# Stage a's attention in two score passes with row maxima fed back into the stack, and the feed-forward down product one tile later

**Profile.** How to read it: one execution, slowest core, us unless ns; L and a number is a source line. 1 busy time by engine, 2 the same in 40 slices (tenths; PEclk the granted TensorE clock), 3 DMA queues, 4 the chain that set the end, 5 groups by cost and what they waited for, 6 DMA issues and landing times. The chain is left out here.

```text
span 4062.6 us, 97872 instructions
## 1 busy us (share of the span) xinstructions
PE 3628.4 (89%) x29218; PEld 2386.0 (59%) x29218; DVE 3235.7 (80%) x9034; ACT 2181.8 (54%) x4615; POOL 919.5 (23%) x955
## 2 busy tenths in 40 slices
PE   4888888888988799999599999999999998899998
PEld 2455555555555566666366666666666666566666
DVE  7788888888887687876488878888888887777786
ACT  3566665665665333333376666666666665333333
POOL 3333333333331112221111111111111110121211
PEclk8999999999999899999799999999999999899999
DMA  4445344435333111111533333333223331111111
GB/s 95 83 93 101 74 90 100 81 77 109 80 75 66 37 44 41 44 41 39 145 70 69 71 67 71 59 59 64 59 59 71 70 63 36 32 46 42 43 44 36
DMA packets 268227, 268.89 MB, mean 66 GB/s; under 512 B 23760, under 2 KB 257104, under 8 KB 267856
## 3 DMA queue, kind: packets, MB, share of 16 engines
q1 hardware_dynamic: 257616, 247.62, 28.3%
q10 hardware_dynamic: 10240, 16.79, 1.7%
HBM read 163.65 MB, written 83.89 MB: 61 GB/s over the span
## 5 line engine op out<-in xcount | busy, mean ns | idle before, releaser
L597 DVE CUSTOM_DVE_ANT_0 b_biased<-b_s_ps,b_table 128x512 f32<-128x512 f32 x1024 | 692.4, 684 | 193.9 <-PE b_s_ps L851 179.7
L745 ACT ACTIVATE b_probs<-b_t_ps 128x512 f32<-128x512 f32 x1024 | 610.3, 596 | 428.0 <-PE b_t_ps L861 428.0
L861 PE MATMUL b_t_ps<-b_flip,b_shifted 128*128 128x128 f32 x4096 | 635.7, 279 | 0.7 <-DVE b_shifted L608 0.4
L861 PEld LDWEIGHTS b_t_ps<-b_flip,b_shifted 128*128 128x128 f32 x4096 | 528.6, 144 | 119.1 <-DVE b_shifted L608 18.6
L745 ACT ACTIVATE a_probs<-a_t_ps 128x128 f32<-128x128 f32 (+3 forms) x1024 | 441.4, 436 | 259.0 <-PE a_t_ps L861 238.8
L597 DVE CUSTOM_DVE_ANT_0 a_biased<-a_s_ps,a_table 128x128 f32<-128x128 f32 (+3 forms) x1024 | 487.3, 485 | 101.5 <-PE a_s_ps L851 45.2
L861 PE MATMUL a_t_ps<-ident,a_shifted 128*128 128x128 f32 x2560 | 471.0, 283 | 99.2 <-DVE a_shifted L608 93.1
L851 PE MATMUL b_s_ps<-b_k_stack,b_q_stack 96*128 96x512 bf16 x1024 | 406.0, 397 | 75.8 <-issue 50.6
L1355 PE MATMUL f_down<-wd_t,f_h_t 128*128 128x256 f32 x1536 | 368.9, 390 | 88.6 <-ACT f_h_t L1292 88.6
L608 DVE TENSOR_SCALAR b_shifted<-b_biased,b_top 128x512 f32<-128x512 f32 x768 | 433.3, 564 | 0.0
L861 PEld LDWEIGHTS a_t_ps<-ident,a_shifted 128*128 128x128 f32 x2560 | 297.3, 142 | 220.4 <-DVE a_shifted L608 119.7
(11 more groups left out here) (162 smaller groups left out, 5627.8 us busy)
## 6 DMA issues: line engine op xcount, KB each, us to landing
qk_parts<-a_parts SPq DMA_DIRECT2D x64, 384.0 KB, 2.6
a_q_stack<-qk_parts SPq DMA_DIRECT2D x192, 128.0 KB, 4.3
a_k_stack<-qk_parts SPq DMA_DIRECT2D x192, 128.0 KB, 4.3
qk_parts<-b_parts SPq DMA_DIRECT2D x64, 384.0 KB, 2.5
b_q_stack<-qk_parts SPq DMA_DIRECT2D x192, 128.0 KB, 4.1
b_k_stack<-qk_parts SPq DMA_DIRECT2D x192, 128.0 KB, 4.6
a_swapped<-a_plain ACTq DMA_DIRECT2D x128, 128.0 KB, 2.3
a_x_in<-in_x SPq DMA_DIRECT2D x16, 512.0 KB, 4.7
```

The lines of the kernel that those rows point to most:

```text
L597: dve.tensor_tensor_reduce(out=biased[:, n % RING, 0:keys], in0=s_ps[n % RING][:, 0:keys], in1=table[:, 0 if rotary else head, first:first ...
L745: act.activation(probs[:, u % 2, m % G, 0:keys // P, :], t_ps[m % 2][:, 0:keys].rearrange("p (k q) -> p k q", q=P), ACT.Exp, scale=-1.0 if ...
L861: ins = pe.transpose(t_ps[m % 2][:, k * P:(k + 1) * P], shifted[:, m % RING, k * P:(k + 1) * P], (ident if rotary else flip)[:, :])
```

**Old kernel.**

| | before |
|---|---|
| median of 3 runs | 4082.59 us (4075.32 to 4083.95) |
| profiled execution | 4064.41 us, span 4062.6 us |
| PE busy | 3628.4 us (89%) |
| DVE busy | 3235.7 us (80%) |
| ACT busy | 2181.8 us (54%) |
| POOL busy | 919.5 us (23%) |
| DMA | 268.89 MB, mean 66 GB/s |

**Computes.**

```python
# stage a: 16 heads of 16 channels
q, k = apply_rope(heads(xn @ Wq + bq)), apply_rope(heads(xn @ Wk + bk))
scores = einsum('bhid,bhjd->bhij', q, k) / sqrt(16)
scores = scores * mask + (1.0 - mask) * -1e9          # mask: lower triangle
out = einsum('bhij,bhjd->bhid', softmax(scores), v)
a_out = x + (out.reshape(B, L, D) @ Wo + bo)
# f1 and f2: every operand rounded to FP4 (E2M1) in blocks of 16
h = silu(fp4(x) @ fp4(w_gate).T) * (fp4(x) @ fp4(w_up).T)
f_out = fp4(h) @ fp4(w_down).T
x = x + layer(layernorm(x))                            # each of the four layers
```

**Patch.** A new function, `causal_attention`, takes the place of `attention` for stage a; `attention` still computes stage b. It works on groups of four heads, 16 slots each, 64 slots a sequence. The first pass computes the masked scores, queries on partitions, for their row maxima alone: after each score product a second bf16 product (identity times a triangle of -4e9) adds the mask in PSUM. The maxima are split in three bf16 parts, turned by TensorE, copied with sign -1 by ScalarE, and one transfer of the sync engine writes these 12 rows below the 96 rows of the q stack, broadcast over the four heads; the k stack has a 0/1 pattern in those rows. The second pass, 28 slots behind the first, computes keys on partitions with 108 rows, so that the product is the score less its maximum, already transposed; ScalarE takes the exponential out of PSUM, GpSimd zeroes the upper half of the diagonal tiles, and one product per head and key tile covers all its queries. Nothing is shifted or transposed in SBUF any more. All transfers are issued by the sync engine, the pair swaps too, and stacks are held and loaded per group of four heads.

In both feed-forward layers the down product moves from three slots back to four, between the two gate and up halves, ahead of the transposes; the copies of the transposed tile move behind the second silu; the addition of the residual moves ahead of `h_round` and `h_magnitude`.

```diff
+FIRST_PASS = (tuple((3, (j,)) for j in range(G)) + tuple((2, (j,)) for j in range(G))
+              + ((1, (0, 1)), (1, (2, 3)), (0, (0, 1)), (0, (2, 3))))
+SECOND_PASS = FIRST_PASS[0:10] + ((0, (0, 1, 2, 3)),)
+FIRST_RING, SECOND_RING = 3, 3
+TOP_AT = 16
+TOP_TURN_AT, TOP_STORE_AT = 18, 19
+SECOND_LAG = 28
+TOP_ROWS = KROWS + G * NPART
...
+            def store_top(b, g):
+
+                sp.wait_ge(top_copied, at(b, NG, g + 1))
+                sp.sem_inc(dma_gate, 1)
+                sp.dma_start(q_stack[g % NG][KROWS:TOP_ROWS, :, :],
+                             top_rows[:, :].unsqueeze(1).to_broadcast([G * NPART, G, L])).then_inc(top_stored, 16)
...
+            def row_max(b, g, i):
...
+                dve.wait_ge(scored, at(b, NG * NF, n + 1))
+                dve.tensor_reduce(out=top[:, g % 2, c, heads[0]:heads[-1] + 1],
+                                  in_=first_ps[n % FIRST_RING][:, 0:len(heads) * keys]
+                                  .rearrange("p (j k) -> p j k", k=keys), op=ALU.max, axis=AX.X).then_inc(maxed, 1)
...
+            def exps(b, g, i):
...
+                act.activation(probs[k][:, heads[0]:heads[-1] + 1, :],
+                               second_ps[second_bank(n)][:, 0:len(heads) * queries]
+                               .rearrange("p (j q) -> p j q", q=queries), ACT.Exp, scale=SCALE).then_inc(exps_done, 1)
...
+            def score(b, g, i):
...
+                for e, j in enumerate(heads):
+                    pe.matmul(out[:, e * keys:(e + 1) * keys], q_stack[g][0:KROWS, j, c * P:(c + 1) * P],
+                              k_stack[g][0:KROWS, j, 0:keys], start=True, stop=False)
+                    ins = pe.matmul(out[:, (e + 1) * keys - P:(e + 1) * keys], ident_bf[:, :], later_bf[:, :],
+                                    start=False, stop=True)
+                ins.then_inc(scored, 1)
...
+            def score_again(b, g, i):
...
+                if i == 0:
+                    pe.wait_ge(top_stored, at(b, 16 * NG, 16 * (g + 1)))
+                since(pe, exps_done, at(b, NG * NS, n - second_back(n) + 1))
+                for e, j in enumerate(heads):
+                    ins = pe.matmul(second_ps[second_bank(n)][:, e * queries:(e + 1) * queries],
+                                    k_stack[g % NG][:, j, k * P:(k + 1) * P], q_stack[g % NG][:, j, k * P:L],
+                                    start=True, stop=True)
+                ins.then_inc(rescored, 1)
...
+            def weigh(b, g, k, more):
...
+                for j in range(G):
+                    ins = pe.matmul(o_ps[VW * j:VW * (j + 1), k * P:L], values[:, k, g % NG * G + j, :],
+                                    probs[k][:, j, :], start=(k == 0), stop=(k == NT - 1), tile_position=(0, VW * j))
+                ins.then_inc(pv_done, 1)
...
                 if tile_in(t):
                     gate_up(t, c, 0)
-                if tile_in(t - 3):
-                    turn_h(t - 3, 1 - c)
+                if tile_in(t - 4):
+                    down(t - 4)
                 if tile_in(t):
                     gate_up(t, c, 1)
                 if tile_in(t - 3):
-                    down(t - 3)
+                    turn_h(t - 3, 1 - c)
                 if pair_in(i + 1):
                     turn_z(i + 1, c)
...
-        attention(nc, "a", True, io["x"], x1, scratch, ident,
...
+        causal_attention(nc, "a", io["x"], x1, scratch, ident,
```

More of the change, by code:

```diff
@@ L41 @@
 K_PARTS = (0, 1, 0, 1, 2, 0)
-SLOTS = len(Q_PARTS)
-KROWS = SLOTS * DH
-LOADS = 16 * 2 * SLOTS
+STACKED = len(Q_PARTS)
+KROWS = STACKED * DH
+LOADS = 16 * 2 * STACKED
 RING = 4
@@ L974, in _ @@
             bodies(pe, body)
+TILE_SLOTS = 16
+SLOTS = TILE_SLOTS * (H // G)
+FIRST_PASS = (tuple((3, (j,)) for j in range(G)) + tuple((2, (j,)) for j in range(G))
+              + ((1, (0, 1)), (1, (2, 3)), (0, (0, 1)), (0, (2, 3))))
+SECOND_PASS = FIRST_PASS[0:10] + ((0, (0, 1, 2, 3)),)
+FIRST_AT = (0, 1, 3, 4, 6, 7, 8, 10, 11, 12, 14, 15)
+SECOND_AT = (0, 1, 3, 4, 6, 7, 8, 10, 11, 12, 14)
+FIRST_RING, SECOND_RING = 3, 3
+NF, NS = len(FIRST_PASS), len(SECOND_PASS)
+TOP_AT = 16
+TOP_TURN_AT, TOP_STORE_AT = 18, 19
@@ new lines @@
+SECOND_LAG = 28
+MASK_AT = (34, 40, 42, 44)
+WEIGH_AT = (43, 43, 47, 47)
+O_COPY_AT, O_TURN_AT, UNIT_AT = 48, 53, 54
+STATS_AT, APPLY_AT, SCALE_AT = (1, 7), (6, 12), (5, 11)
+USES = (("item", 3, 64), ("turn", None, 5), ("z", 0, 17), ("z", 1, 19), ("turn", None, 21), ("item", 0, 24),
+        ("item", 1, 32), ("turn", None, 37), ("heads", 0, 40), ("heads", 1, 42), ("out", 0, 45), ("out", 1, 48),
+        ("turn", None, 53), ("item", 2, 56), ("v", 0, 59), ("v", 1, 62))
+USE_AT = {(kind, n): s for kind, n, s in USES if kind != "turn"}
@@ new lines, with second_bank, second_back @@
+RESIDUAL_AT, TAKE_AT = 50, 52
+PLACE_AT = (1, 4, 20, 36)
+SWAP, SINE, ROTATE, HIGH, REST, MIDDLE, LOW, SAVE = 1, 7, 8, 10, 11, 13, 14, 16
+LOAD_AT = ((48, 52, 54, 56), (60, 62, 64, 68), (80, 84, 86, 88), (92, 94, 96, 100))
+X_STORE_AT = 51
+CAUSAL_TAIL = 52
+TOP_ROWS = KROWS + G * NPART
+GROUP_LOADS = 16 * 2 * STACKED
+def second_bank(n):
+    return n % (NS * (H // G)) % SECOND_RING
+def second_back(n):
+    return next(d for d in range(1, 2 * SECOND_RING) if second_bank(n - d) == second_bank(n))
@@ L1041, in run @@
         def run(eng, slot):
-            for t in range(4):
+            for t in range(6):
                 slot(t, t % 2, t // 2)
-            with eng.Fori(2, pairs - 3) as i:
+            with eng.Fori(3, pairs - 3) as i:
                 for c in range(2):
                     slot(2 * i + c, c, i)
-            for t in range(2 * (pairs - 3), NTOK + 3):
+            for t in range(2 * (pairs - 3), NTOK + 4):
                 slot(t, t % 2, t // 2)
@@ L1079, in slot @@
             def slot(t, c, i):
-                if tile_in(t - 3):
-                    sp.wait_ge(added, t - 2)
+                if tile_in(t - 4):
+                    sp.wait_ge(added, t - 3)
                     sp.sem_inc(dma_gate, 1)
-                    sp.dma_start(dst_tile[t - 3, :, :], x_out[:, 1 - c, :]).then_inc(stored[1 - c], 16)
-                    if tile_in(t - 1):
-                        sp.dma_start(x_res[:, 1 - c, :], src_tile[t - 1, :, :]).then_inc(res_loaded[1 - c], 16)
+                    sp.dma_start(dst_tile[t - 4, :, :], x_out[:, c, :]).then_inc(stored[c], 16)
+                    if tile_in(t - 2):
+                        sp.dma_start(x_res[:, c, :], src_tile[t - 2, :, :]).then_inc(res_loaded[c], 16)
                 if c == 1 and pair_in(i + 3):
@@ L1240, in slot @@
                         h_product(t, c, i, 1)
+                    if tile_in(t - 4):
+                        add_down(t - 4, c, i - 2)
                     if pair_in(i - 1):
                         h_round(i - 1)
-                    if tile_in(t - 3):
-                        add_down(t - 3, 1, i - 2)
                     if pair_in(i + 2):
@@ L1253, in slot @@
                         h_product(t, c, i, 1)
+                    if tile_in(t - 4):
+                        add_down(t - 4, c, i - 2)
+                    if tile_in(t):
                         h_magnitude(i)
-                    if tile_in(t - 3):
-                        add_down(t - 3, 0, i - 1)
             run(dve, slot)
@@ L1307, in slot @@
                     z_apply(i + 2)
-                if tile_in(t - 3):
-                    h_copy(t - 3)
                 if tile_in(t):
@@ L1313, in slot @@
                     z_abs(i + 2)
+                if tile_in(t - 3):
+                    h_copy(t - 3)
                 if pair_in(i + 1):
@@ L1383, in build @@
         wd_t = ctx.enter_context(nc.sbuf_tensor("wd_t", [P, FT, D], FP32))
-        attention(nc, "a", True, io["x"], x1, scratch, ident,
[L1385 to L1388, removed]
+        causal_attention(nc, "a", io["x"], x1, scratch, ident,
+                         {k: io["a_w" + k] for k in ("q", "k", "v", "o")},
+                         {k: io["a_" + k] for k in ("bq", "bk", "gamma", "beta")},
+                         {"bv": io["a_bv"], "bo": io["a_bo"], "cos": io["cos"], "sin": io["sin"]},
+                         ((io["w_gate"], io["w_up"], io["w_down"]), wgu_t, wd_t))
         feed_forward(nc, "f1", x1, x2, ident, wgu_t, wd_t)
```

633 lines of the change are left out of this document (added).

**Forecast.** The prediction took TensorE and VectorE together to bind stage a, and TensorE's wait for ScalarE's copy to cost the feed-forward layers time. 4083 less 198 (stage a) less 60 (feed-forward) gave about 3825 us, between 3720 and 3950.

**Effect.** Change in run time: -3.6%.

| | before | after |
|---|---|---|
| median (4 runs each) | 4078.95 us | 3933.59 us |
| ratio, 95% interval | | 0.9643 [0.9626, 0.9661] |
| profiled execution, its span | 4064.41 us, 4062.6 us | 3935.60 us, 3933.9 us |
| PE, DVE, ACT, POOL busy | 3628, 3236, 2182, 920 us | 3452, 2963, 1971, 1040 us |

The kernel became 145 us faster. A stretch ends where VectorE begins the last residual addition of its sequence or layer; 3.3 us follow the last one in both. A pair is the time from one `f_h_q` of VectorE (one pair of tiles) to the next in the steady part of a layer.

A forecast was written before the change was run, and what follows sets the result against it.

The forecast's parts named there:

- its 13 us a sequence: Stage a's steady loop: from 75 to about 62 us a sequence, times 16, 208 us off.
- a count of transposes in 200 us: Stage a before: 427 transposes in 200 us at 160 a sequence, so 2.67 sequences, 75 us each.
- about 57 forecast: Stage a after: TensorE's work a sequence comes to about 57 us, from 67 us.
- about 52 forecast: Stage a after: VectorE's work, 29 us of maxima and some 23 of norms, biases and splitting, about 52 us a sequence.
- 17 us on the second pass and the mask products: Stage a, TensorE's added work a sequence: about 10 us for the second score products, 7 for 64 mask products.
- the 24 to 29 us counted for them: Stage a: removing the transposes, 78.1 us of merged time, takes some 24 to 29 us a sequence off TensorE.
- TensorE and VectorE as binding together: Stage a before: both engines set the pace, 178.7 and 176.2 us busy of 200.
- The waits that the forecast left to TensorE: Stage a after: some waits stay, so a sequence takes about 62 us with TensorE at about 57.
- The filling and draining: Stage a's start and end: both get longer and cost about 10 us of the 208 gained.
- the feed-forward one: Both feed-forward layers: the later down product removes TensorE's wait for ScalarE's copy, up to 85 us, 60 counted.
- The rival that was named: Stage a: queued maxima's transfer holds 64 second passes 7 us each, costing 450 us, about 4275 us; any slower result 0.11.

**Why the prediction was right in direction and range, and where it was wrong.**

The main cause of the 145 us is stage a's steady loop: a sequence went from 77.8 to 65.6 us, and 13 sequences account for 158.6 us of the traces. The forecast was 75 to 62, so its 13 us a sequence stand beside 12.2 measured (the 75 came from a count of transposes in 200 us). TensorE's busy time per sequence came out at 57.2 us, about 57 forecast, and VectorE's at 50.7 us, about 52 forecast. For TensorE that is in part luck: the forecast put 17 us on the second pass and the mask products, and making both of them a second time added only 8.8 us, so, as far as busy times at different clocks can be added, the removed transposes gave less than the 24 to 29 us counted for them.

Why the loop became shorter was only half right. The prediction read TensorE and VectorE as binding together and then counted the transposes' time as time gained. Taking 96 of the 160 transposes a sequence out of the old loop alone made a sequence longer, 77.8 to 83.5 us: TensorE's waits for VectorE's shifted scores grew from 80.7 to 140.2 us over 13 sequences, its granted clock fell from 0.98 to 0.86, and at that clock it was busy 68.3 us a sequence with a sixth fewer instructions (68.9 before). That the clock is all of the loss is argued from these numbers, not shown. Giving 8.8 of the 11.7 us of TensorE's busy time back in the new loop (every product of the second pass and of the mask made twice) made its sequence 71.0 us, still 6.8 below the old one. So 5.4 of the 12.2 us hang on those 8.8 us of work, and 6.8 stay without them. The 6.8 come from the 2.9 us that were not given back, from VectorE's lighter load (67.6 to 50.7 us) or from the new order, in which a group's exponentials start a dozen slots after its last maximum and a score product waits only for the row maximum of three products back. These were not told apart: 3.0 us taken off VectorE in the old loop went with 1.9 us, which speaks for the load, but a larger relief was not tried, nor was VectorE given its work back in the new loop. TensorE's waits for stack transfers, 16.1 us over 13 sequences before, are gone too; what they were worth was not tried.

The waits that the forecast left to TensorE, 5 us a sequence, came out at 8.4. They have a place, and it shows that the two engines do not bind together in the new loop but one after the other. In the first group of each sequence both norms of the next sequence stand between the row maxima on VectorE, and 5.9 of the 8.4 us lie there. That group takes 20.3 us, and 20.3 to 20.4 us with the mask products left out or with TensorE's work given back: VectorE sets it. The other three groups, 45.1 us together, went to 50.6 us with the work given back: there it is mainly TensorE. So halving the maxima in all four groups took 10.4 us off VectorE and only 2.3 us off the sequence, 1.5 of them in the first group; leaving out the mask products took 0.7 us off, none of it in the first group.

The filling and draining was mis-sized. Sixteen times 12.2 us would be 195 us; stage a gained 152, so filling and draining cost 43 us, where the forecast had 10. The first sequence ended 34 us later than before. GpSimd writes the 0/1 rows of four stacks, 22.9 us, ahead of the scale of the first norm in its queue; VectorE waited 22.4 us for that scale. With these instructions moved behind the first splits the first pass started 20.4 us earlier and the kernel took 3913.8 us, about 20 less. The remaining 16 us at the start, where the turns and splits of the first sequence's q and k (four items) and its values come ahead of the loop, were not tried. The end of stage a gained 27.4 us, about what two sequences should.

The step that failed outright is the feed-forward one: that the later down product takes away TensorE's wait for ScalarE's copy, for 60 us. The layers became 23 us longer. The wait did not go, it grew from 14.6 to 18.4 us in 200 us, because the same change put the copy behind the second silu and `z_abs` on ScalarE; and it was slack. TensorE's idle time had been read as what set the pace, since nearly all of it had one name. With the copy moved ahead so that TensorE's wait for it vanished, a pair of tiles took 18.63 us, no change at all. By the timelines a pair is timed by a ring through VectorE, GpSimd and ScalarE, and the residual addition, 0.42 us of VectorE's time, was moved out of that ring's waiting time into its work: 18.25 to 18.63 us a pair. With that addition alone put back a pair took 18.30 us and the two layers 12.4 us less. For the other 10.6 us of the 23 no cause was shown; with the addition put back 6 of them lie at the layers' ends, behind the last `f_h_q`, and the later down product, which no run undid, may be what lengthens those.

The rival that was named, the maxima's transfer stuck behind stack loads, did not come about: in all of stage a TensorE's second pass waited once for that transfer, 0.6 us.

```profile
PE a_second_ps L1694 <- DMA a_q_stack<-a_top_rows: 0.6, 1, 0.6
```

The forecast of 3825 us missed by 109 us: by the traces 82 for the feed-forward layers (23 lost, 60 forecast as gained) and 46 for stage a (152 gained, 198 forecast), less some 17 us by which the difference of the medians (145.4 us) is larger than that of the traces (128.7 us) and 4 us by which the kernel before came out below the 4083 us of the forecast.

**What to carry to other kernels.**

An engine's largest wait is worth its time only if that engine is on the ring that sets the period: follow the idle time of the other engines too (here VectorE's 3.9 us a pair) round until it closes, and ask of each moved instruction whether it leaves or enters that ring. Work taken off TensorE in a loop of short hand-overs can go with a lower granted clock and a longer loop, so a removal is to be judged together with the idle time that it leaves. Before asking which engine sets a loop, cut one turn of it into its parts: here VectorE set the first group of a sequence and TensorE mainly the other three, and every edit that was meant to decide between the two for the whole loop gave half an answer. Look also at what a new prologue puts ahead of the first instruction that others wait for.

**What the runs showed of the hardware that was not expected.**

TensorE's granted clock fell and rose within one sequence. From 500 to 512 us of the changed kernel TensorE was about half busy (2.86 and 3.03 of 5 us, then 0.40 of 2), from 512 to 518 us the granted clock was 0.50, that is 1.2 GHz, and from 520 us on, after dense work, 1.00 again. The same 512-column product reads 0.39 us at the higher level and 0.63 us at the lower, in TensorE's timeline:

```profile
510.89 0.23 PE L1667 MATMUL a_first_ps<-a_k_stack,a_q_stack 96*128 96x128 bf16 x1 [1.23 <-DVE a_top L1435]
...
516.43 0.63 PE L1667 MATMUL a_first_ps<-a_k_stack,a_q_stack 96*128 96x512 bf16 x1
...
529.48 0.39 PE L1667 MATMUL a_first_ps<-a_k_stack,a_q_stack 96*128 96x512 bf16 x1
```

The Trainium skill's page "TensorE: Matmul & The Clock Gate", section "A second HAM failure mode: psum-queue depth-cycling", tells of a kernel that idles briefly between groups of products and loses throughput to its clock going down and up; the old loop with fewer transposes agrees, 83.5 us a sequence at 0.86 against 77.8 at 0.98.

VectorE's `TENSOR_SCALAR` out of SBUF took 0.40 us for 256 elements at one time and 1.24 us at another. In the 13 sequences of the changed kernel 65 of the 104 such instructions of the two norms took longer than 0.5 us; every one of them began during an instruction of GpSimd and ended 0.15 us after one. One ran from 504.87 to 506.11 us, while GpSimd's `a_parts` ran from 504.81 to 505.96 us. In the kernel before, the same instructions all took 0.40 to 0.41 us; there the shift by the maximum met it, 0.34 to 1.77 us for 256 elements between 400 and 600 us. The norm's second scaling, from 400 to 600 us, before and after:

```profile
L562 DVE TENSOR_SCALAR a_z<-a_y,a_mv,a_rstd 128x256 f32<-128x256 f32 x12 | 4.9, 408 | 0.0
...
L1401 DVE TENSOR_SCALAR a_z<-a_y,a_mv,a_rstd 128x256 f32<-128x256 f32 x12 | 9.9, 841 | 0.8 <-POOL a_rstd L1290 0.8
```

That makes 3.3 us a sequence more, in the very group that VectorE sets. It fits the halved shift too, which saved 3.0 us a sequence and not 10, though no run took GpSimd away to show it. The Trainium skill's page "SBUF — State Buffer", section "Who interferes with whom", says that such an operation can share a port pair with GpSimd and that the later of the two waits for the whole of the other's instruction; these rows agree.
